# Sending row maxima to the second attention pass in two halves of the heads, and moving the second norm's transposition

**Profile.** The page is one execution under the profiler, slowest core; times in us unless marked ns, Lnnn a source line. Parts: engine busy times, 40 slices in busy tenths (PEclk is TensorE's granted clock), DMA queues, the critical chain, the costliest instruction groups (busy, mean ns, idle before and its releaser), DMA issues. The chain is left out here.

```text
span 781.7 us, 14720 instructions
## 1 busy us (share of the span) xinstructions
PE 622.6 (80%) x5193; PEld 459.4 (59%) x5193; DVE 602.3 (77%) x967; ACT 445.9 (57%) x636; POOL 161.5 (21%) x221
## 2 busy tenths in 40 slices
PE   4588899889989898998899876797999840035998
PEld 2457777767777677777677654343544310015997
DVE  6437887888788888878887888687569999797442
ACT  1436456546654664565466544434489993975762
POOL 4220222132113212220321100000023220770000
PEclk9689999999999999999999997799999995558999
DMA  7334223413440442144133310200024342600533
GB/s 188 116 48 49 29 34 63 63 18 43 61 47 14 60 61 33 27 61 61 20 42 56 55 56 14 81 1 0 1 120 189 129 162 88 239 0 1 159 118 96
DMA packets 39205, 52.82 MB, mean 68 GB/s; under 512 B 5724, under 2 KB 31772, under 8 KB 39164
## 3 DMA queue, kind: packets, MB, share of 16 engines
q1 hardware_dynamic: 38012, 51.49, 29.4%
q10 hardware_dynamic: 1152, 0.79, 0.5%
HBM read 22.74 MB, written 16.81 MB: 51 GB/s over the span
## 5 line engine op out<-in xcount | busy, mean ns | idle before, releaser
L803 DVE TENSOR_REDUCE mx<-ps 126x2 f32<-126x504 f32 (+1 forms) x192 | 125.7, 676 | 30.6 <-PE ps L651 29.3
L794 DVE TENSOR_TENSOR sbr<-ps,biasT 126x504 f32<-126x504 f32 x192 | 120.0, 676 | 23.8 <-PE ps L669 22.5
L879 ACT ACTIVATE pt<-sbr 126x504 f32<-126x504 f32 x192 | 110.8, 617 | 29.5 <-DVE sbr L794 23.8
L669 PE MATMUL ps<-q_st,k_st 66*126 66x252 f16 (+1 forms) x512 | 66.0, 254 | 21.0 <-DVE sbr L794 16.1
L648 PE MATMUL ps<-biasN,antib 126*126 126x504 bf16 x192 | 74.1, 386 | 3.4 <-DMA k_st<-kl 3.4
L651 PE MATMUL ps<-k_st,q_st 65*126 65x252 f16 (+1 forms) x512 | 73.7, 245 | 0.0
L1145 PE MATMUL ps<-x2t,wgT 128*128 128x504 f16 x288 | 66.1, 389 | 9.0 <-ACT gat L1511 5.7
L651 PEld LDWEIGHTS ps<-k_st,q_st 65*126 65x126 f16 x512 | 59.3, 137 | 16.9 <-issue 1.9
L669 PEld LDWEIGHTS ps<-q_st,k_st 66*126 66x126 f16 x512 | 49.2, 139 | 30.8 <-DVE sbr L794 20.9
L1145 PE MATMUL ps<-x2t,wuT 128*128 128x504 f16 x288 | 63.0, 376 | 5.1 <-ACT raws L1525 5.1
L1478 PE MATMUL ps<-wdT,raws 128*126 128x256 f16 x480 | 64.5, 277 | 2.8 <-DVE raws L1422 2.8
(11 more groups left out here) (199 smaller groups left out, 1406.2 us busy)
## 6 DMA issues: line engine op xcount, KB each, us to landing
up_raw<-raws SPq DMA_DIRECT2D x11, 756.0 KB, 3.2
x2t<-up_raw SPq DMA_DIRECT2D x6, 756.0 KB, 6.5
q_st<-qh SPq DMA_DIRECT2D x32, 128.0 KB, 3.7
k_st<-kh SPq DMA_DIRECT2D x32, 128.0 KB, 5.1
res<-hall SPq DMA_DIRECT2D x16, 252.0 KB
x2t<-res SPq DMA_DIRECT2D x16, 252.0 KB
out<-x2t SPq DMA_DIRECT2D x16, 252.0 KB
raws<-up_raw SPq DMA_DIRECT2D x5, 756.0 KB, 4.3
```

The lines of the kernel that those rows point to most:

```text
L669: last = nc.tensor.matmul(ps[0:TT, score_bank[name, part], n * w:(n + 1) * w], kS[par][0:P2_ROWS, hd, kt], qS[par][0:P2_ROWS, hd, N - w:N] ...
L794: nc.vector.tensor_tensor(sbr[0:TT, n % 4].rearrange("p (h w) -> p h w", w=w), ps[0:TT, score_bank[name, n], 0:2 * N].rearrange("p (h w) - ...
L803: nc.vector.tensor_reduce(mx[0:TT, 0 if w == TT else 1, heads[0]:heads[-1] + 1], ps[0:TT, score_bank[name, n], 0:2 * N].rearrange("p (h w) ...
L879: nc.scalar.activation(pt[0:TT, n // 3 % 2, n % 3], sbr[0:TT, n % 4], ACT.Exp).then_inc(S["exp_r"], 1)
```

**Starting point.**

| | us |
|---|---|
| median of the three timed runs | 789.38 |
| the profiled execution, its own time | 783.44 |
| its span in the trace | 781.7 |
| busy TensorE matmul / VectorE / ScalarE / GpSimd | 622.6 / 602.3 / 445.9 / 161.5 |
| first row-maxima transposition (step 0) | at 64.06 |
| the same of step 15 | at 461.41 |
| the feed-forward part begins | at about 490 |

**Computes.**

```python
h = tok(x)                     # windows of 5 frames @ W + b, relu, affine: 252 positions x 256 channels
h = h + attn(layernorm(h))     # 16 heads of 16 channels, relative-position bias, causal mask, softmax, @ Wo + bo
h = h + ffn(layernorm(h))      # activations and weights quantised by their largest absolute value; gate, up, down

# attn
sim  = einsum('bhid,bhjd->bhij', q, k) * scale + bias[h, i, j]
sim  = where(j > i, -max, sim)
attn = softmax(sim, axis=-1)
out  = einsum('bhij,bhjd->bhid', attn, v)
```

**Patch.** The row maxima travel in two halves. Heads 0 to 7 (pieces 0 to 5) are transposed by `mTA` within step b, as soon as their six pieces are reduced, and are negated, copied and landed for the next step. Heads 8 to 15 go at the start of the next step as `mTB`. P2[0] waits for the first half alone, P2[6] for the second. In the next step the second pass begins directly behind `wo`, and q and k come behind P2[3]. `x2T` moves from between conv 1 and P2[5] to behind P1[5]; VectorE's `ax` moves along. The rings are dealt out anew: `mTB` stands ahead of q, `mTA` between x2T and onT, and OT0 takes the bank of PV.

```diff
-        mneg = sba("mneg", [H, NP], F16)
+        mneg = sba("mneg", [H // 2, 2, NP], F16)
...
-        PE_ORDER = [("mT", 0, 0), ("q", 1, 0), ("q", 1, 1), ("k", 1, 0), ("k", 1, 1)] + P2[0:4] + [
...
+        PE_ORDER = [P2[0], P2[1], ("mTB", 0, 0), P2[2], P2[3], ("q", 1, 0), ("q", 1, 1), ("k", 1, 0), ("k", 1, 1),
...
-        DVE_ORDER = [("h2", -1), ("stats2", -1), ("ql", 1), ("kl", 1), ("ax", -2)] + P2 + P1[0:4] + [
...
+        DVE_ORDER = [P2[0], ("h2", -1), P2[1], P2[2], ("stats2", -1), ("ql", 1), P2[3], ("kl", 1), P2[4], P2[5]
+                     ] + P2[6:12] + P1[0:3] + [("stats", 2), P1[3], ("ax", -2), P1[4], ("xl", 3), P1[5],
...
-        ACT_ORDER = [("mneg", 0), ("qh", 1), ("kh", 1), ("xn2", -1)] + P2[0:3] + [("x2", -1)] + P2[3:7] + [
...
+        ACT_ORDER = [("mnegB", 0), P2[0], P2[1], ("qh", 1), P2[2], ("kh", 1), P2[3], P2[4], P2[5], P2[6],
+                     ("osb", 0, 0), P2[7], P2[8], ("xn2", -1), P2[9], P2[10], ("relu", 2), P2[11],
+                     ("osb", 0, 1), ("va", 1), ("osb", 0, 2), ("xh", 3), ("osb", 0, 3), ("x2", -1), ("xn", 2),
+                     ("mnegA", 1), ("onh", 0), ("xnh", 2)]
...
-        MISC = [[("q", "ql_r", 1, 1, 1), ("conv", "relu_r", 1, 1, 2), ("xnT", "xnl_r", 1, 1, 2)],
-                [("mT", "mneg_r", 1, 1, 0), ("k", "kl_r", 1, 1, 1), ("x2T", "x2_r", 1, 1, -1), ("v", "va_r", 1, 1, 1),
-                 ("xT", "xl_r", 1, 1, 3), ("OT0", "on_r", 2, 1, 0), ("onT", "onl_r", 1, 1, 0)]]
+        MISC = [[("mTB", "mneg_r", 2, 2, 0), ("q", "ql_r", 1, 1, 1), ("conv", "relu_r", 1, 1, 2),
+                 ("xnT", "xnl_r", 1, 1, 2)],
+                [("k", "kl_r", 1, 1, 1), ("v", "va_r", 1, 1, 1), ("xT", "xl_r", 1, 1, 3), ("x2T", "x2_r", 1, 1, -1),
+                 ("mTA", "mneg_r", 2, 1, 1), ("onT", "onl_r", 1, 1, 0)]]
...
-        misc_bank |= {"OT1": OB + 1, "wo": OB}
+        misc_bank |= {"OT0": OB, "OT1": OB + 1, "wo": OB}
...
-                elif name == "mT":
-                    wait(pe, "mx_r", 12 * (c + 1))
+                elif name in ("mTA", "mTB"):
+                    half = "AB".index(name[2])
+                    wait(pe, "mx_r", 12 * c + 6 * (half + 1))
                     misc_free(pe, name, b)
                     for t in range(2):
-                        last = nc.tensor.matmul(bank[0:H, t * TT:(t + 1) * TT], mx[0:TT, t, :], identf[0:TT, 0:TT],
+                        last = nc.tensor.matmul(bank[0:H // 2, t * TT:(t + 1) * TT],
+                                                mx[0:TT, t, half * H // 2:(half + 1) * H // 2], identf[0:TT, 0:TT],
                                                 start=True, stop=True)
...
                     if part == 0:
-                        wait(pe, "mneg_in", 16 * (c + 1))
+                        wait(pe, "mneg_in", 32 * c + 16)
+                    elif part == 6:
+                        wait(pe, "mneg_in", 32 * c + 32)
...
-                wait(sp, "mneg_r", b + 1)
-                sp.dma_start(qS[par][P1_ROWS:P2_ROWS], mneg[:]).then_inc(S["mneg_in"], 16)
+                sent, ready = valued(sp, 32 * b + 16), valued(sp, 2 * b + 2)
+                wait(sp, "mneg_in", sent)
+                wait(sp, "mneg_r", ready)
+                sp.dma_start(qS[par][P1_ROWS:P2_ROWS, H // 2:H], mneg[:, 1]).then_inc(S["mneg_in"], 16)
...
+            if runs(b, 1):
+                unregistered(sp, b)
+                sent, ready = valued(sp, 32 * (b + 1)), valued(sp, 2 * b + 3)
+                wait(sp, "mneg_in", sent)
+                wait(sp, "mneg_r", ready)
+                sp.dma_start(qS[odd][P1_ROWS:P2_ROWS, 0:H // 2], mneg[:, 0]).then_inc(S["mneg_in"], 16)
```

More of the change, by code:

```diff
@@ L365, in dve_first @@
                 nc.vector.memset(t[:, :, N:NP], 0.0).then_inc(S["dve_init"], 1)
-            nc.vector.memset(mneg[:, N:NP], 0.0).then_inc(S["dve_init"], 1)
+            nc.vector.memset(mneg[:, :, N:NP], 0.0).then_inc(S["dve_init"], 1)
             dve.wait_ge(S["lines_ps"], 2)
@@ L455, in audio_tower @@
-        DVE_ORDER = [("h2", -1), ("stats2", -1), ("ql", 1), ("kl", 1), ("ax", -2)] + P2 + P1[0:4] + [
-                     ("stats", 2), P1[4], ("xl", 3), P1[5], ("on", 0, 0), P1[6], ("on", 0, 1), P1[7], P1[8], P1[9],
-                     ("onl", 0), P1[10], P1[11], ("xnl", 2)]
-        ACT_ORDER = [("mneg", 0), ("qh", 1), ("kh", 1), ("xn2", -1)] + P2[0:3] + [("x2", -1)] + P2[3:7] + [
-                     ("osb", 0, 0)] + P2[7:10] + [("relu", 2)] + P2[10:12] + [
-                     ("osb", 0, 1), ("va", 1), ("osb", 0, 2), ("xh", 3), ("osb", 0, 3), ("xn", 2), ("onh", 0),
-                     ("xnh", 2)]
+        PE_ORDER = [P2[0], P2[1], ("mTB", 0, 0), P2[2], P2[3], ("q", 1, 0), ("q", 1, 1), ("k", 1, 0), ("k", 1, 1),
+                    P2[4], P2[5], ("conv", 2, 0), P2[6], ("conv", 2, 1), P2[7], ("conv", 2, 2), ("PV", 0, 0),
+                    P2[8], ("conv", 2, 3), P2[9], ("conv", 2, 4), P2[10], ("PV", 0, 1), ("conv", 2, 5),
+                    P2[11], ("v", 1, 0), P1[0], ("v", 1, 1), P1[1], P1[2],
+                    ("PV", 0, 2), P1[3], ("xT", 3, 0), P1[4], ("PV", 0, 3), P1[5], ("x2T", -1, 0), P1[6],
+                    ("OT0", 0, 0), ("OT1", 0, 0), P1[7], ("mTA", 1, 0), P1[8], ("onT", 0, 0), P1[9], P1[10],
+                    ("xnT", 2, 0), P1[11], ("wo", 0, 0), ("wo", 0, 1)]
@@ L801, in dve_step @@
                     if n == 0:
-                        wait(dve, "mT_ps", c)
+                        wait(dve, "mT_ps", 2 * c)
                     nc.vector.tensor_reduce(mx[0:TT, 0 if w == TT else 1, heads[0]:heads[-1] + 1],
@@ L914, in act_step @@
                                              scale=r[0:TT, t:t + 1]).then_inc(S[f"xn{sfx}_r"], 1)
-                elif name == "mneg":
-                    wait(act, "mT_ps", c + 1)
-                    wait(act, "mneg_in", 16 * c)
-                    nc.scalar.activation(mneg[:, 0:N], misc("mT")[0:H, 0:N], ACT.Copy, scale=-1.0
-                                         ).then_inc(S["mneg_r"], 1)
+                elif name in ("mnegA", "mnegB"):
+                    half = "AB".index(name[4])
+                    wait(act, "mT_ps", 2 * c + half + 1)
+                    wait(act, "mneg_in", 32 * c + 16 * half - 16)
+                    nc.scalar.activation(mneg[:, half, 0:N], misc("mT" + name[4])[0:H // 2, 0:N], ACT.Copy,
+                                         scale=-1.0).then_inc(S["mneg_r"], 1)
                 elif name == "xnh":
```

1 line of the change is left out of this document (added).

**Effect.** New time over old: 0.9888, so faster.

The changed kernel takes 780.32 us (median of four runs, 779.99 to 781.68) beside 789.3 us for the kernel before (median of four runs, of 784.41, 789.22, 789.38 and 1610.16 us; the last is no measure of the kernel, and the ratio leaves it out): a ratio of 0.9888, 95% interval 0.9854 to 0.9921. The forecast was 781.6 us, and within 2% of before. By its interval the gain of 1.1% is a real one, and it is smaller than those 2%. The profiled execution took 780.43 us, with a span of 778.7 us. Against the profiled execution of before, 783.44 us, that is only 3.0 us less, where the medians differ by 9.

The account below looks back on a forecast made before the run. No engine alone bounds: TensorE is busy 24.12 and VectorE 22.45 of 26.81 us, and TensorE's waits are the gain. Savings of 2.4 + 2.9 + 2.1 + 0.4 = 7.8 us from 789.38 give 781.6 us; range 771 to 794.

Parts of the forecast that it names:

- Part A: Step start on TensorE to P1[0]: 13.75 to 12.77 us, gain 0.98 us, with a new 0.73 us wait for kl's copy.
- first rival: The copies of q and k do not bind P1[0]: a step gains 0.95 us, 771.4 us in all; chance 0.20.
- second rival: Copies of q and k land later than counted: break-even 0.56 us late, 795.6 us at 1.0 us late; chance 0.15.
- Part B: P1[0] to OT0: 6.38 to 7.14 us, a loss of 0.76 us, with x2T now ahead of OT0.
- Part C: OT0 to the end of the step: 6.68 us, no change, with 0 to 0.3 us as bounds.
- The clock in the loop: Granted clock in the loop steps: stays at 1.00, with a loop period of 26.6 us.
- third rival: Two nearby waits lower the clock in each loop step, some 3 us a step, 817 us; chance 0.05.
- Start of step 0: Beginning of step 0: the 0.78 us wait for mx is half filled, a gain of 0.4 us.
- Step 14: Step without convolution: P1[0] reaches the copies sooner and gains nothing.
- Step 15: Last step: the 2.31 us wait for the maxima gives way to six pieces on VectorE, a gain of 2.1 us.

Follow-up runs that it names:

- e3: The changed kernel without the sixth copy into the stacks, the low half of k: 770.76 us, ratio 0.9753.
- e4: The changed kernel with x2T back in the second pass, behind PV 0, with xn2, x2 and the PSUM ring order moved to match: 770.83 us, ratio 0.9754.
- e6: e5 with P1[2] ahead of PV 2 on TensorE: 773.06 us, ratio 0.9767.
- e8: The kernel before without the copy of the row maxima, its waits and the subtraction of the maximum: 788.2 us, ratio 0.9983.
- e9: The kernel before with unread matmuls filling TensorE's waits, 12 ahead of P2[4] in step 14 and 18 ahead of P2[0] in step 15: 784.38 us, ratio 0.9921.
- e5: The kernel before with VectorE's list alone changed, sbr[0] ahead of kl and ax behind sbr[10]: 776.59 us, ratio 0.9841.
- e12: e4 with one more edit, ax behind P2[10] on VectorE: 767.95 us, ratio 0.9745.

**Why the prediction was right, point by point.**

**Part A, copies that bind: right, with its size.** 12.77 us were forecast and 12.91 measured. The wait is 0.60 us in place of 0.73, because TensorE's own work up to P1[0] came to 12.31 us and not to 12.04. The first copy goes out 3.96 us into the step (3.89 forecast), the queue takes 8.87 us (8.83), P1[0] starts 0.08 us behind it (0.05). e3 takes the copy away, and the wait goes with it. The first rival, in which they do not bind, fell. For kl an estimate by the formula of the Trainium skill, page "DMA: Bandwidth & Descriptors", section "Anatomy of one DMA" (about 2.0 us plus the bytes over 436 GB/s, fitted on the GpSimd path and not on SyncE's queue), would be some 2.3 us. The row of the changed kernel shows 5.6 us from issue to landing, as that of before did, and the measurement decides. The second rival fell too: the copies are later than counted by 0.1 us, not by the 0.56 us of its break-even.

**Part B, x2T in front of OT0: right.** 7.14 us were forecast, 7.13 measured. e4 shows that the place of x2T is what costs. The terms hold one by one in the trace. The move of P1[2] and ax were to bring xl 0.10 us nearer to P1[0]; it is 0.14 us nearer. From the start of xl to OT0 the forecast added 0.86 us to 0.56; it is 1.45 us, so 0.89 us more. e6 found only 0.16 us for the move of P1[2], but there VectorE's wait goes over to P1[3], which the changed kernel's list avoids.

**Part C: right.** 6.68 us forecast, 6.56 measured; onT does not wait.

**The clock in the loop: right.** It stayed at 1.00 with idle times of 0.44 and 0.70 us some 6 us apart. The third rival fell.

**The ends: two terms were mis-sized.** "Start of step 0 ... 0.4 us" missed that P2[0] is now the first instruction there, and that nothing covers the first half's trip in step 0: 0.94 us of waiting in all three profiled executions, +0.7 us. "Step 14 ... gains nothing" should have been a loss of 0.7 us (0.8 in the mean of three): that P1[0] reaches the copies sooner was seen, but not that in this step they land behind the place where P1[0] stood before (12.67 us into it, to 12.34), and that part B's loss (0.48 us) comes in here too. "Step 15 ... 2.1 us" came out at 0.8 us in the first pair and at 2.2 us in the mean of three executions of each, so it stands. e8 shows that it takes the new order: with the copy alone gone, x2T comes no sooner in that step. The wait for the maxima is at P2[6] and 0.60 us long; under 1.5 us was forecast.

**The total: right by its steps in the loop, and at the ends partly by luck.** The first profiled pair gives -3.0 us, three executions of each -5.4 us, the medians -9. The forecast of -7.8 lies between: the sum asked 2.4 us more than the traces give, mostly at the start of step 0 and in step 14, and the timed runs gave some 3.6 us that no trace shows. That the two nearly cancel is luck. Not in the sum is that before loses some us at its ends in some executions: late copies in steps 0 and 1, and waits with the low clock behind them in steps 14 and 15; e9 gets 5.4 us back in the timed runs. That the changed kernel's advantage beyond the loop comes from there is my reading, in line with e9 but not shown: timed runs leave no trace. The 3.6 us between the two measures stay open.

**What the change really is.** Its two ideas are worth different things. Taking VectorE's backlog off P2[4] wins the 1.30 us, and e5 does that with one line. The second pass in front of q delays the copies of q and k by 1.1 us, and x2T in front of OT0 costs 0.97 us a step against its place in e4. The net of 0.25 us a step is what is left of them. What the halves themselves bring does not show in before's loop: they give the copy slack. The first one is issued 4.0 us before the next step begins. P2[0] and P2[6] wait 1.5 us for the maxima in the whole trace of the changed kernel, of e4 and of e12 (0.94 us in step 0, 0.6 us in step 15); in e5 and e6, which have one copy and no other wait to cover it, these waits add up to 6.5 and 8.0 us. e6 has the shorter loop step (25.25 us to 25.33), and e12 the lower median (767.95 to 773.06 us, in different sessions). No run takes the halves alone into e5.

**What to carry to other kernels.**

When work is moved ahead of the producer of a transfer, follow that transfer to its consumer first: the full queue here moved as a block, and its end moved by as much as its first issue. Before a stage is moved on the engine that waits, look whether the list of the engine it waits for can be reordered instead. Before a wait is removed, look what stands behind it: e8 and e6 each took one away, and the next took its place. And when the loop and the total disagree, profile each kernel more than once: the loop repeats to 0.05 us, while step 14 differs by 2 us between executions of one kernel, and the first pair gave 0.8 us for step 15 where three of each give 2.2.
